# Partition maxima through TensorE, first tiles in the lower banks, and four stages with steps moved, in a four-layer graph network on one core

**Profile.** The page is one execution under the profiler, slowest core; times in us unless marked ns, Lnnn a source line. Parts: engine busy times, 40 slices in busy tenths (PEclk is TensorE's granted clock), DMA queues, the critical chain, the costliest instruction groups (busy, mean ns, idle before and its releaser), DMA issues.

```text
span 600.3 us, 12084 instructions
## 1 busy us (share of the span) xinstructions
PE 560.5 (93%) x4535; PEld 351.5 (59%) x4535; DVE 338.8 (56%) x1483; ACT 211.4 (35%) x580; POOL 100.1 (17%) x104
## 2 busy tenths in 40 slices
PE   4679899999999999999999999999999999999981
PEld 3578799999994544444444545554554444555540
DVE  4882372333323563333314687788779763676876
ACT  4530011100011110000032478778778555532433
POOL 3870100000000010000001112212122210330322
PEclk9979999999999999999999999999999999999996
DMA  8999999999940000000000001100100020110000
GB/s 230 108 108 108 106 109 108 108 108 108 109 44 4 5 14 0 1 0 1 19 0 19 18 26 30 36 13 25 36 1 20 17 86 3 36 55 36 18 36 35
DMA packets 23897, 29.17 MB, mean 49 GB/s; under 512 B 11296, under 2 KB 11936, under 8 KB 23840
## 3 DMA queue, kind: packets, MB, share of 16 engines
q0 software_dynamic: 8704, 16.78, 27.8%
q1 hardware_dynamic: 15136, 11.62, 6.4%
HBM read 72.43 MB, written 4.19 MB: 128 GB/s over the span
## 4 chain that ended last, share of the span: by engine, by line
PE 82%; DVE 10%; issue 3%; POOL 1%; ACT 1%; DMA 1%; SPq 0%; DVEq 0%; POOLq 0%
PE acc L1565 50%; PE acc L1375 9%; PE acc L1376 9%; PE acc L1405 4%; PE acc L1412 3%; PE acc L1395 1%; PE acc L1463 1%; PE acc L1462 1%; PE acc L1461 1%; DMA x<-x_rows 1%; POOL rs L1029 1%; PE acc L1497 1%; DVE hs_a L372 1%; PE acc L1468 1%; DVE mean L414 1%
## 5 line engine op out<-in xcount | busy, mean ns | idle before, releaser
L1565 PE MATMUL acc<-adj,hs_a 128*128 128x512 fp8e4 x1024 | 227.7, 379 | 2.8 <-DVE hs_a L561 2.0
L1565 PEld LDWEIGHTS acc<-adj,hs_a 128*128 128x128 f16 x1024 | 99.3, 98 | 116.7 <-DVE hs_a L561 2.2
L1375 PE MATMUL acc<-region_op,adj 128*128 128x133 f16 x1024 | 127.1, 224 | 5.0 <-issue 3.6
L1376 PE MATMUL acc<-region_op,adj 128*128 128x132 f16 x1024 | 127.2, 223 | 0.0
L1565 PE MATMUL acc<-adj,region_op 128*128 128x512 fp8e4 x512 | 118.3, 379 | 0.0
L1375 PEld LDWEIGHTS acc<-region_op,adj 128*128 128x128 fp8e4 x1024 | 100.9, 99 | 6.5 <-issue 3.7
L1376 PEld LDWEIGHTS acc<-region_op,adj 128*128 128x128 fp8e4 x1024 | 100.8, 98 | 0.1
L1565 PEld LDWEIGHTS acc<-adj,region_op 128*128 128x128 f16 x512 | 49.3, 98 | 56.7 <-issue 4.0
L1029 POOL TENSOR_TENSOR region_st<-region_st,small 128x4 f32<-128x4 f32 (+1 forms) x39 | 44.9, 1151 | 204.3 <-ACT w L1167 131.3
L1029 POOL TENSOR_TENSOR rs<-rs,small 128x4 f32 (+3 forms) x27 | 30.9, 1147 | 267.9 <-DVE rs L389 251.4
L1146 ACT ACTIVATE hs_a<-rowbuf 128x512 f32 (+1 forms) x8 | 5.0, 630 | 117.3 <-DVE rowbuf L395 117.3
(11 more groups left out here) (239 smaller groups left out, 682.7 us busy)
## 6 DMA issues: line engine op xcount, KB each, us to landing
adj<-adj_pieces POOLq DMA_DIRECT2D x32, 512.0 KB, 66.2
p_rows<-rowbuf SPq DMA_DIRECT2D x8, 256.0 KB, 2.0
region_op<-p_rows SPq DMA_DIRECT2D x8, 256.0 KB, 3.1
out_rows<-x SPq DMA_DIRECT2D x7, 256.0 KB, 2.0
x<-x_rows SPq DMA_DIRECT2D x3, 512.0 KB, 7.6
region_st<-matrices SPq DMA_DIRECT2D x1, 768.0 KB, 9.8
x<-x_rows SPq DMA_DIRECT2D x2, 256.0 KB, 4.4
hT<-region_op SPq DMA_TRANSPOSE x32, 2.3
```

The costliest lines, as they stand in the source:

```text
L1375: mm(bank[TG + it % TG][:, 0:HI], adj8[:, it, jt, :], op0[:, jt, 0:HI], start=(jt == 0), stop=False)
L1376: last = mm(bank[TG + it % TG][:, 0:LO], adj8[:, it, jt, :], op0[:, jt, HI:OPW], start=False, stop=(jt == NT - 1))
L1565: last = mm(dst, hs[:, jt, part, :], adj8[:, c * TG:(c + 1) * TG, jt, :], start=(k == 0), stop=(k == 2 * NT - 1))
```

**Timings so far.**

| what | value |
|---|---|
| median of 3 runs | 603.34 us (602.39 to 603.65) |
| the profiled execution's own time | 602.1 us |
| its span, first to last instruction | 600.3 us |
| PE busy | 560.5 us, 93% of the span |
| DVE / ACT / POOL busy | 338.8 / 211.4 / 100.1 us |
| mean granted TensorE clock | 0.985 |

**Task.**

```python
h = relu(layernorm(x)); x = x + attention(h, adj, W, a)            # layer 0, 4 heads of 32
h = relu(layernorm(x)); x = x + h @ W_self + (adj @ h / deg) @ W_neigh          # layer 1
h = relu(layernorm(x)); x = x + gru(relu((adj @ h) @ W_msg.T + b_msg), h)       # layer 2
h = relu(layernorm(x)); x = x + hyperbolic(h, adj, embed, layer, biases)        # layer 3
# layer 0: e[i,j,h] = (s_i[i,h] + s_j[j,h]) / sqrt(32), masked by adj, softmax over j, then @ (h @ W)
```

**Patch.**

1. **Maxima.** The two `partition_all_reduce` of POOL go. Five spread values and nine weight maxima now lie side by side (`maxima`, 128 x 14). At tile 4 PE transposes them into `bank[7]`; DVE takes the maximum along the row (14 x 128) and scales the 14 x 14 identity by it (`diagonal`); before tile 6 PE multiplies it by a 14 x 128 block of ones, which spreads each maximum over 128 partitions; DVE copies the result (`maxima_all`). Tile 7, which uses bank 7, waits for that copy.
2. **Weights.** DVE now runs `low_operand(0)`, the copy, `spread_is_wide` and `prepare_weights` between `attend(0)` and `attend(1)`.
3. **Banks.** The tiles 0 to 3 are summed in banks 0 to 3, and the wait on `acc_read` before tile 4 goes. Before the first `aggregate(0, ...)`, at tile 8, PE waits for `acc_read` 1.
4. **Moved steps.** Six matmuls of SECOND go ahead of the last `update_back`; `new_transposes` goes ahead of six matmuls of THIRD; in the last group `norms` of the group before moves from matmul 8 to 14, and `bottom` from 14 to 20.

```diff
+N_TOP = NM
+N_MAX = 5 + N_TOP
-        top, topall = small[:, 232:241], small[:, 241:250]
+        top, topall = small[:, 220:220 + N_TOP], small[:, 229 + N_TOP:229 + 2 * N_TOP]
-        ext, extall = small[:, 211:220], small[:, 220:229]
+        ext, extall = small[:, 211:220], small[:, 220 + N_TOP:229 + N_TOP]
+        maxima, maxima_all = small[:, 215:215 + N_MAX], small[:, 224 + N_TOP:224 + N_TOP + N_MAX]
+        diagonal = small[0:N_MAX, 80:80 + N_MAX]
-        ones_row = hT[0:4, 0:P]
+        ones_rows = hT[0:N_MAX, 0:P]
...
-                sums = acc[:, TG:2 * TG, :]
+                sums = acc[:, 0:TG, :] if isinstance(g, int) and g == 0 else acc[:, TG:2 * TG, :]
...
             attend(0, None)
-            attend(1, 0)
+            dve.wait_ge(S["extT_full"], 2)
+            me.link(v.tensor_reduce(rden[0:N_MAX, 0:1], bank[7][0:N_MAX, 2 * P:3 * P], AX.X, ALU.max))
+            v.tensor_scalar(diagonal, ident[0:N_MAX, 0:N_MAX], rden[0:N_MAX, 0:1], None, ALU.mult).then_inc(S["diag_ready"], 1)
+            low_operand(0, 0, xn, hs_a)
+            dve.wait_ge(S["topall_ready"], 1)
+            copy(maxima_all, bank[7][:, 3 * P:3 * P + N_MAX]).then_inc(S["spreadall_ready"], 1)
             spread_is_wide()
             prepare_weights(me)
+            attend(1, None)
...
-            pool.wait_ge(S["spread_ready"], 1)
-            q.partition_all_reduce(extall[:, 4:9], ext[:, 4:9], P, bass.bass_isa.ReduceOp.max).then_inc(S["spreadall_ready"], 1)
-            pool.wait_ge(S["top_ready"], 1)
-            q.partition_all_reduce(topall, top, P, bass.bass_isa.ReduceOp.max).then_inc(S["topall_ready"], 1)
...
             def attend(it, jts):
 
+                dst = bank[it] if it < FIRST_TILES else bank[TG + it % TG]
                 for jt in jts:
-                    mm(bank[TG + it % TG][:, 0:HI], adj8[:, it, jt, :], op0[:, jt, 0:HI], start=(jt == 0), stop=False)
-                    last = mm(bank[TG + it % TG][:, 0:LO], adj8[:, it, jt, :], op0[:, jt, HI:OPW], start=False,
+                    mm(dst[:, 0:HI], adj8[:, it, jt, :], op0[:, jt, 0:HI], start=(jt == 0), stop=False)
+                    last = mm(dst[:, 0:LO], adj8[:, it, jt, :], op0[:, jt, HI:OPW], start=False,
                               stop=(jt == NT - 1))
...
-                          FOURTH + 4: {8: (norms, FOURTH + 3), 14: (bottom, FOURTH + 3)}}
+                          FOURTH + 4: {14: (norms, FOURTH + 3), 20: (bottom, FOURTH + 3)}}
...
             for it in range(FIRST_TILES, NT):
                 if it % TG == 0:
                     if it >= 2 * TG:
+                        pe.wait_ge(S["acc_read"], 1)
                         aggregate(0, 2 * it - 4 * TG, 2 * it - 2 * TG)
-                    pe.wait_ge(S["acc_read"], it // TG)
+                        pe.wait_ge(S["acc_read"], it // TG)
...
+                if it == TG:
+                    pe.wait_ge(S["spread_ready"], 1)
+                    pe.wait_ge(S["top_ready"], 1)
+                    nc.tensor.transpose(bank[7][0:N_MAX, 2 * P:3 * P], maxima, ident[:]).then_inc(S["extT_full"], 1)
+                if it == TG + 2:
+                    pe.wait_ge(S["diag_ready"], 2)
+                    mm(bank[7][:, 3 * P:3 * P + N_MAX], ones_rows, diagonal, start=True, stop=True).then_inc(S["topall_ready"], 1)
+                if it == TG + 3:
+                    pe.wait_ge(S["spreadall_ready"], 1)
                 tile_is_in(it)
                 attend(it, range(NT)).then_inc(S["acc_full"], 1)
...
             embed(FIRST - 2)
+            aggregate(SECOND, 0, 6)
             update_back(FIRST - 1)
-            aggregate(SECOND, 0, 40)
+            aggregate(SECOND, 6, 40)
             aggregate(THIRD, 0, 11)
             aggregate(FIRST, 36, 40)
-            aggregate(THIRD, 11, 26)
+            aggregate(THIRD, 11, 20)
             new_transposes(FIRST - 1)
+            aggregate(THIRD, 20, 26)
             own_part(FIRST - 1)
             embed(FIRST - 1)
```

More of the change, by code:

```diff
@@ L404, in _ @@
             v.memset(log_split, math.log(SPLIT))
-            v.memset(ones_row, 1.0)
+            v.memset(ones_rows, 1.0)
             me.link(v.memset(phalf, 0.5))
@@ L1366, in _ @@
             pe.wait_ge(S["diag_ready"], 1)
-            mm(bank[7][:, P:P + 4], ones_row, rden[0:4, 4:8], start=True, stop=True).then_inc(S["extall_ready"], 1)
+            mm(bank[7][:, P:P + 4], ones_rows[0:4, :], rden[0:4, 4:8], start=True, stop=True).then_inc(S["extall_ready"], 1)
             pe.wait_ge(S["wlo_ready"], 1)
             def attend(it, jts):
+                dst = bank[it] if it < FIRST_TILES else bank[TG + it % TG]
                 for jt in jts:
-                    mm(bank[TG + it % TG][:, 0:HI], adj8[:, it, jt, :], op0[:, jt, 0:HI], start=(jt == 0), stop=False)
-                    last = mm(bank[TG + it % TG][:, 0:LO], adj8[:, it, jt, :], op0[:, jt, HI:OPW], start=False,
+                    mm(dst[:, 0:HI], adj8[:, it, jt, :], op0[:, jt, 0:HI], start=(jt == 0), stop=False)
+                    last = mm(dst[:, 0:LO], adj8[:, it, jt, :], op0[:, jt, HI:OPW], start=False,
                               stop=(jt == NT - 1))
```

**Effect.** The edit saved 1.1% of the run time.

The changed kernel takes 595.93 us in the median (595.77 to 596.64), the kernel before 602.87 beside it. The ratio is 0.9887, 95% interval [0.9856, 0.9918]: 4.9 to 8.7 us faster. In a later repetition, beside the kernel before on the same chip, the ratio was 0.9906 [0.9884, 0.9929]. The profiled executions of the two took 602.1 and 596.02 us; their spans differ by 600.3 - 594.2 = 6.1 us.

What follows compares the result with a forecast made beforehand. PE's queue of work was taken as the bound, so closed PE holes pay: 2.2 (attention) + 2.3 (steps behind it) + 1.0 (end) = 5.5 us, 603.34 - 5.5 = 597.8 us; 8 in 10 range 596.0 to 600.6.

Steps and rivals of the forecast that it cites:

- Bank and maxima, on PE: Attention up to tile 8: holes of 1.5 and 2.1 us close, PE adds 0.5; tile 8 starts 3.1 us earlier.
- The feed takes a part of it back: Tile 31: PE waits 0.8 to 0.9 us for the last adj transfer, so attention ends 2.2 us earlier, not 3.1.
- The hole that was removed: PE's wait ahead of tile 8's first layer-1 matmuls, for hs_a of group 0: 1.98 us, priced at 2.1, closes.
- Steps behind attention: Last layers: gaps ahead of update_back and own_part shrink by the moved matmuls; 2.3 us together, lower bound 1.9.
- The end: Last group: bottom's 1.3 us wait closes, but DVE has only 1.02 us idle; gain 1.0 us, bounds 0 and 1.02.
- The slower one: Rival: rs of group 0 stays late, new waits chain PE to it, tile 8 7.4 us later; 607.4 us, chance 0.04.
- The slack of 0.4 us at the last operand group: Layer 3: last operand group ready at 502.86, PE needs it at about 503.3, so no wait there.
- The change does not act: Rival: the holes move entire to the next waits; within 1.2 us of 603.3, chance 0.04.
- closed holes come back: Rival: later feed, tight points late, or last unit stays put; gain 2 to 4, 600.3 in the middle, chance 0.20.
- The feed does not bind: Rival: adj lands a microsecond earlier, attention gives 3.1 us; 596.9 us, chance 0.10.

Runs made afterwards that it cites:

- the second trace: Changed kernel profiled again, nothing altered, beside the kernel before on the same chip: 596.41 us against 601.37, ratio 0.9906.
- the first trace: First profiled execution of the unaltered changed kernel: 596.02 us, where its median was 595.93 us.
- the one without the late moves, The attention parts alone: Changed kernel with part 4 taken back, so parts 1 to 3 only: 600.23 us against 601.20 before, ratio 0.9982.
- the weights late: Changed kernel with spread test and weights put behind attend(1) again, as before the change: 595.90 us, ratio 0.9901.
- the transposes: Changed kernel plus 27 unused identity transposes on PE in the hole ahead of the first attention matmul: 596.17 us, beside 596.41.

**Why the prediction was right, and where it was off.**

The measured 595.93 us lies 0.07 us below the range of 596.0 to 600.6 and 1.9 us below the point. The direction and the places were right; the total was too small, 5.5 us against 6.1 between the two profiled executions and 6.9 between the medians.

**Bank and maxima, on PE.** Right in every position. Tile 8 was forecast for 68.0 and started at 68.32. The two PE additions were costed at 0.5 us; they took 0.11 and, from the last matmul of tile 5 at 58.39 to the first of tile 6 at 58.86 less one pace, 0.41: as forecast. None of the new waits held PE. Tile 8 was late by 0.3 because the stretch at half clock at the start of attention lasted until 37.6 instead of 36.7, which no term held. Banks alone, costed as a separate saving of 1.5 us, are worth nothing without the maxima; beside them they are worth 0.1 to 1.4 us by the runs, and the feed can take a part.

**The feed takes a part of it back.** This was the right mechanism, and shown: by the wait of 0.19 us in the second trace, by two waits when PE came earlier, and by a delay that passed on in full. Its size was off. I expected it to cost 0.8 to 0.9 us. By the time from tile 8 to the end of attention it took nothing in the first trace and in the one without the late moves, 0.6 in the second trace, 0.3 with the weights late and 0.8 with the transposes. The end at 166.9 in the first trace is therefore PE's own pace and not the feed, and that it agrees with the second is chance. In the profiled pair attention gave 2.8 and not 2.2 us. The landing itself came 0.7 us earlier in this execution (172.2 for 172.9), 0.4 of it by an earlier start of the whole stream, and that covers the 0.6 between. PE for its part came to tile 8 at 59.0 us behind the first issue, where the forecast has 68.0 - 9.7 = 58.3, so it had little left to wait for.

**The hole that was removed had no fixed length.** This is the term that was mis-sized most. I took 1.98 us from one trace. It hangs on when POOL comes to `rs`, 24 to 26 us behind its last issue of `adj`, and on when PE gets there, which moves with the stretch at half clock at the start of attention (this ended at 35.8 and PE stood from 66.8 on where the hole was 2.28; at 37.5 and 67.6 where it was 2.26). It was 1.98, 2.26 and 2.28 us in the three traces of that attention, and 2.40 with the banks moved. In the last two the clock then fell, for another 0.8 and 1.4 us on the eight matmuls alone. By the means of three traces each, 170.3 - 167.1 = 3.2 us is what attention gave, 1.0 more than forecast. With 2.4 and 1.0 from behind it the sum is 6.6 in place of 5.5; the two ratios for the whole change put it at 6.8 and 5.6. The spread of the kernel before, 598.7 to 604.6 in some ninety runs, against 595.0 to 597.3 for the changed one, fits this: one is set by POOL, the other by PE's own pace or the transfers. That POOL's time is what spreads the runs is argued from a few traces, not shown run by run.

**Steps behind attention.** 2.3 forecast, 2.4 found. The slack of 0.4 us at the last operand group held: no wait of PE near 500.

**The end.** 1.0 forecast, 1.0 found. The last L955 has no idle time ahead of it; DVE's own work is now the bound there, as said.

**The rivals.** The slower one, `rs` of group 0 late, did not happen because the cause of the late `rs` was the reductions, as argued: with them back the kernel took 607.75 us. Its price of 607.4 looks exact by luck. It was 4.1 us above a median before of 603.34, and the kernel ran 6.0 above a median of 601.77, as the price held nothing for the clock. "The change does not act" and "closed holes come back" are out. "The feed does not bind", at 596.9 us, came nearer to the measured time than the point did. Its condition was half met: the landing came 0.7 us earlier and not a microsecond, and in that execution the feed took nothing. In others it took 0.3 to 0.8 us, and delayed it took 2.7. So the feed lies at the edge of binding, where the forecast had it bind by 0.9 us.

**What stays open.** The attention parts alone gave 0.2 to 2.0 us by the runs, while the traces say 1.7 to 3.2. The parts add up to 3.6 us by their medians and the whole to 5.0 to 6.9; by the ratios it is 1.1 + 3.6 = 4.7 against 5.6 and 6.8. These intervals overlap, so a part that is missing is not shown. One reason why the traces say more can be read from the times: the executions that gave 170.6 and 171.1 took 602.96 and 600.25 us, 1.4 and 1.6 us above the medians of their kernels, so the mean of 170.3 is probably later than the usual. No run separates this from the rest.

**What to carry to other kernels.**

Before a hole on the bounding engine is priced, follow what made it to its own source. Here a queue on another engine set it, so closing the hole ahead of it gave nothing, and its length changed from run to run. Then look for the next thing that is timed from elsewhere (a transfer stream, a flag chain): it can cap the gain, and work that seems free to move may be the cover of such a chain. And where one trace gives the length of a hole, ask what the other executions of the same kernel show.

**What the runs showed of the hardware.**

- Two reductions over partitions on POOL are recorded with 0.39 and 0.49 us, but the next small operation in its queue started 13.2 to 15.7 us behind the second one's end, with nothing recorded in between, and the first started 8.0 to 9.3 us behind the last recorded issue. The Trainium skill ("GPSIMD Engine Reference", Instruction dispatch) names about 6 us without a record for a freshly loaded kernel; the runs here are above twice that behind the reductions.
- After a hole of 1.98 or 2.26 us on PE the granted clock stayed at 1.00; after 2.28 us it was 0.69, and after 2.40 us 0.52, over the next eight matmuls of 512 columns, which then took 2.5 and 3.2 us in place of 1.74. As 2.26 and 2.28 us are as good as the same, the length of the hole alone does not tell whether the clock falls. The two levels are 2.4 and 1.2 GHz.
- 27 fp32 transposes of 128 columns, put in the 3.6 us hole at the start, ran at a granted clock of 0.50 for the most part and took 5.3 us (29.51 to 34.83). In that trace the clock was at 0.50 already from 27.5 on. In the trace of the same transposes with work moved ahead of tiles 30 and 31 they began at 28.35 at a clock of 1.00, and it fell at 29.6 all the same and was 0.50 until 33.0, when attention started. In both the attention matmuls behind them ran at full clock from the first.
